# Two-layer mixer and expert kernel: 3 KB weight rows, expert slots numbered by partition, one row-maximum transpose per group, and a new order of issue

## The edit

At the start the expert weights are copied in DRAM into `w_d`, where one partition's up, gate and down parts of an expert stand in one row of 3 KB, so that a block's weights come in one transfer. Slot numbers run by partition (slot = partition x 15 + block), so fetches and stores have rows of up to 2 KB; the fetch is cut into quads of blocks with a ring of three buffers. The selection weights of `stack` are laid out over all 128 rows with zeros, `mrow` does one 128x128 transpose in place of four of 128x4, `pv` works on two key blocks at a time with a ring of three `probs` buffers, and scatter and gather are eight steps each, due 0.01 us apart. Many due times and the per-engine offsets of `LATER` (not shown, now given for nearly all kinds of step on all engines) have new values. Bookkeeping that only follows from this is left out below.

```diff
...
 WRING = 6
+XRING = 3
+PRING = 3
...
 PERIOD = 167.91
-MIX_START = 0.83
+MIX_START = 0.91
 MIX_EVERY = 5.92
-DECAYS_BEFORE = 6.46
-CROSS_BEFORE = 5.51
-FINISH_AFTER = 5.05
-UNIT_START = 4.0
+DECAYS_BEFORE = 5.86
+CROSS_BEFORE = 3.74
+FINISH_AFTER = 4.73
+UNIT_START = 4.02
 UNIT_EVERY = 9.78
 GATE_AFTER = 2.82
-DOWN_AFTER = 8.0
-XT_BEFORE = 6.51
-WEIGHTS_BEFORE = 18.6
-GATHER_AFTER = 4.73
-COMBINE_AFTER = 41.45
-YOUT_AFTER = 0.58
+DOWN_AFTER = 8.1
+XT_BEFORE = 4.68
+WEIGHTS_BEFORE = 16.02
+GATHER_AFTER = 7.39
+COMBINE_AFTER = 26.98
+YOUT_AFTER = -0.16
 NORM0_AT = 100.17
-NORMT_AFTER = 5.02
-ROUTE_AFTER = 1.38
-RANK_AFTER = 4.6
-SCATTER_AFTER = 7.81
-FETCH_AFTER = 17.09
-LAYER1_AFTER = 22.0
-NORM1_AFTER = 2.28
-ROUTE1_AFTER = 7.14
-QK_EVERY = 3.07
-SOFT_AFTER = 13.47
-STACK_BEFORE = 7.99
-PV_AFTER = 3.49
-MROW_AFTER = 6.15
-HEADS_AFTER = 2.18
-LAST_AFTER = 4.31
-
+NORMT_AFTER = 4.16
+ROUTE_AFTER = 1.67
+RANK_AFTER = 4.58
+SCATTER_AFTER = 8.0
+FETCH_AFTER = 12.99
+LAYER1_AFTER = 20.48
+NORM1_AFTER = 2.85
+ROUTE1_AFTER = 8.52
+QK_EVERY = 4.13
+SOFT_AFTER = 18.43
+STACK_BEFORE = 8.25
+PV_AFTER = 3.56
+MROW_AFTER = 3.09
+HEADS_AFTER = 2.12
+LAST_AFTER = 5.4
+SCATTER_EVERY = 0.01
+GATHER_EVERY = 0.01
+FETCH_BEFORE = 17.25
+
...
     for layer in (0, 1):
-        due[layer, "gather"] = due[layer, "yout", QUADS - 1] + GATHER_AFTER
-        due[layer, "combine"] = due[layer, "gather"] + COMBINE_AFTER
+        for i in range(2 * NT):
+            due[layer, "gather", i] = due[layer, "yout", QUADS - 1] + GATHER_AFTER + GATHER_EVERY * i
+        due[layer, "combine"] = due[layer, "gather", 2 * NT - 1] + COMBINE_AFTER
     due[1, "mixed"] = due[1, "combine"] + 1.0
...
         due[layer, "rank"] = due[layer, "route"] + RANK_AFTER
-        due[layer, "scatter"] = due[layer, "rank"] + SCATTER_AFTER
-        due[layer, "fetch"] = due[layer, "scatter"] + FETCH_AFTER
+        for i in range(2 * NT):
+            due[layer, "scatter", i] = due[layer, "rank"] + SCATTER_AFTER + SCATTER_EVERY * i
+        for m in range(QUADS):
+            due[layer, "fetch", m] = max(due[layer, "scatter", 2 * NT - 1] + FETCH_AFTER, due[layer, "xT", m] - FETCH_BEFORE)
     every = PERIOD / (NG * HG * NT)
...
             due[1, "soft", HG * g + i % HG, i // HG] = soft_at
-            if i % HG == HG - 1:
-                due[1, "pv", g, i // HG] = soft_at + PV_AFTER
+            if i % (2 * HG) == 2 * HG - 1:
+                due[1, "pv", g, i // (2 * HG)] = soft_at + PV_AFTER
         due[1, "stack", AQ, g] = max(start + every * HG * NT * g - STACK_BEFORE, due[1, "qk", AK] + 0.1)
...
         due[1, "headsT", g] = soft_at + PV_AFTER + HEADS_AFTER
-    due[1, "attnv"] = due[1, "pv", NG - 1, NT - 1] - PERIOD + 1.0
+    due[1, "attnv"] = due[1, "pv", NG - 1, 1] - PERIOD + 1.0
     due[1, "outT"] = due[1, "headsT", NG - 1] + LAST_AFTER
...
         v1 = v1_all[:, :, 0:(DK + 1) * NH].rearrange("p q (h k) -> p q h k", k=DK + 1)
-        rowmax = sb("rowmax", [P, NG, NT, HG])
-        m_hi = sb("m_hi", [HG, T], F32R)
-        m_lo = sb("m_lo", [HG, T], F32R)
-        probs = sb("probs", [P, 2, HG, T])
+        rowmax = sb("rowmax", [P, 2, P])
+        m_hi = sb("m_hi", [NT * HG, P], F32R)
+        m_lo = sb("m_lo", [NT * HG, P], F32R)
+        probs = sb("probs", [P, PRING, HG, T])
         oT = sb("oT", [P, T])
...
         expert_loads += [(xs_d[i][b * P:(b + 1) * P, :], zero_sb[:]) for i in range(2) for b in range(NB)]
-        NSET = 16
-        PLACED = 14
+        for i, parts in enumerate(((up0, gate0, down0), (up1, gate1, down1))):
+            expert_loads += [(w_d[i][:, :, 0, :], parts[0][:, 0:E, :]), (w_d[i][:, :, 1, :], parts[1][:, 0:E, :]),
+                             (w_d[i][:, :, 2, :].rearrange("p e (f c) -> p e f c", f=FT), parts[2][:, 0:E, :, :])]
+        NSET = 18
+        PLACED = 17
...
             def fetch(s):
                 n, layer = s[:2]
+                m, i = s[3], NUMBER[s]
+                count = min(4, NB - 4 * m)
                 sp.wait_ge(scattered[layer], 16 * 2 * NT * (n + 1))
-                if n > 0:
-                    sp.wait_ge(filled[MISC[layer]], fill((n - 1, layer, "xT", QUADS - 1), MISC[layer]))
-                else:
+                if n == 0:
                     sp.wait_ge(s_expert, 16 * len(expert_loads))
-                sp.dma_start(xs_sb[layer][:], xs_d[layer][:, :].rearrange("(b p) c -> p b c", p=P)).then_inc(fetched[layer], 16)
+                if i >= XRING:
+
+                    old = FETCHES[i - XRING]
+                    used = (old[0], old[1], "xT", old[3])
+                    sp.wait_ge(filled[MISC[old[1]]], fill(used, MISC[old[1]]))
+                sp.dma_start(xs_sb[:, i % XRING, 0:count, :],
+                             xs_d[layer][:, :].rearrange("(p b) c -> p b c", p=P)[:, 4 * m:4 * m + count, :]).then_inc(fetched[i % XRING], 16)
             def weights(s):
                 n, layer, _, b = s
                 i = NUMBER[s]
                 slot = i % WRING
+                if i == 0:
+                    sp.wait_ge(s_expert, 16 * len(expert_loads))
                 sp.wait_ge(place_math[layer], PLACED * (n + 1))
                 if i >= WRING:
...
                 e = sp.value_load(expert[layer][n % 2][0:1, b:b + 1], min_val=0, max_val=E - 1)
-                sp.dma_start(wbuf[:, slot, 0, :], (up0, up1)[layer][:, e, :]).then_inc(w_in[slot], 16)
-                sp.dma_start(wbuf[:, slot, 1, :], (gate0, gate1)[layer][:, e, :]).then_inc(w_in[slot], 16)
-                sp.dma_start(wbuf[:, slot, 2, :].rearrange("p (f c) -> p f c", f=FT), (down0, down1)[layer][:, e, :, :]).then_inc(w_in[slot], 16)
+                sp.dma_start(wbuf[:, slot, :, :], w_d[layer][:, e, :, :]).then_inc(w_in[slot], 16)
...
                     sp.wait_ge(gathered[layer], 16 * 2 * NT * n)
-                sp.dma_start(ys_d[layer][4 * m * P:(4 * m + count) * P, :].rearrange("(b p) c -> p b c", p=P),
+                sp.dma_start(ys_d[layer][:, :].rearrange("(p b) c -> p b c", p=P)[:, 4 * m:4 * m + count, :],
                              y_sb[:, i % 2, 0:count, :]).then_inc(y_out[i % 2], 16)
...
                     ps = room(s, misc)
-                    r = slice(32 * g, 32 * g + 32)
-                    mm(ps[:], select_sb[r, 2 * k, :], qk_hi[r, k, :], start=True, stop=False)
-                    mm(ps[:], select_sb[r, 2 * k + 1, :], qk_lo[r, k, :], start=False, stop=True).then_inc(filled[misc], 1)
+                    mm(ps[:], select_sb[:, 2 * k, g, :], qk_hi[:, k, :], start=True, stop=False)
+                    mm(ps[:], select_sb[:, 2 * k + 1, g, :], qk_lo[:, k, :], start=False, stop=True).then_inc(filled[misc], 1)
                 elif kind == "smax":
...
                     ps = room(s, misc)
-                    for q in range(NT):
-                        last = nc.tensor.transpose(ps[0:HG, q * P:(q + 1) * P], rowmax[:, g, q, :], ident_sb[:])
-                    last.then_inc(filled[misc], 1)
+                    nc.tensor.transpose(ps[:, 0:P], rowmax[:, g % 2, :], ident_sb[:]).then_inc(filled[misc], 1)
                 elif kind == "soft":
...
                 elif kind == "pv":
-                    g, k = which
+                    g, half = which
                     pe.wait_ge(emptied[MISC[1]], fill((n, 1, "attnv"), MISC[1]))
-                    last = (n, 1, "soft", HG * g + HG - 1, k)
-                    b = fills(last)[0]
-                    pe.wait_ge(emptied[b], fill(last, b))
-                    ps = room(s, VB) if k == 0 else bank[VB]
-                    for j in range(HG):
-                        last = mm(ps[32 * j:32 * j + 32, :], v1_all[:, k, (DK + 1) * (HG * g + j):(DK + 1) * (HG * g + j) + VCOLS], probs[:, k % 2, j, :],
-                                  start=k == 0, stop=k == NT - 1, skip_group_check=True)
+                    for k in (2 * half, 2 * half + 1):
+                        last = (n, 1, "soft", HG * g + HG - 1, k)
+                        b = fills(last)[0]
+                        pe.wait_ge(emptied[b], fill(last, b))
+                    ps = room(s, VB) if half == 0 else bank[VB]
+                    for k in (2 * half, 2 * half + 1):
+                        slot = (NT * (NG * n + g) + k) % PRING
+                        for j in range(HG):
+                            last = mm(ps[32 * j:32 * j + 32, :], v1_all[:, k, (DK + 1) * (HG * g + j):(DK + 1) * (HG * g + j) + VCOLS], probs[:, slot, j, :],
+                                      start=k == 0, stop=k == NT - 1, skip_group_check=True)
                     last.then_inc(pv_done, 1)
                 elif kind == "headsT":
                     pe.wait_ge(emptied[VB], fill((n, 1, "pv", which[0], 0), VB))
...
                         act.wait_ge(mrow_in, 32 * group)
-                    A(m_hi[:], ps[0:HG, :], ACT.Copy, scale=-1.0).then_inc(mhi_done, 1)
+                    A(m_hi[:], ps[0:NT * HG, 0:P], ACT.Copy, scale=-1.0).then_inc(mhi_done, 1)
                 elif kind == "soft":
...
```

(130 more changed lines are left out.)

1 line of the change is left out of this document (removed).

## The computation

```python
xn = _layernorm(x, axis=-1)
s = _L0_attn_ref(xn, ...)               # linear attention with decay (wkv), 2 heads of 64
g = _silu(_L0_ffn_ref(xn, ...))         # top 2 of 8 experts, softmax weights
x = x + s * g
xn = _layernorm(x, axis=-1)
s = _L1_attn_ref(xn, ...)               # softmax attention, 16 heads of 8
g = _silu(_L1_ffn_ref(xn, ...))         # top 2 of 8 experts, sigmoid gates, and a shared expert
x = x + s * g
```

## Baseline

| | |
|---|---|
| time, median of 3 runs | 3195.45 us (3191.62 to 3197.75) |
| profiled execution: time, span | 3193.25 us, 3191.5 us |
| TensorE matmul busy | 2711.5 us (85%) |
| VectorE busy | 1766.6 us (55%) |
| ScalarE busy | 1456.0 us (46%) |
| GpSimd busy | 985.4 us (31%) |
| mean granted TensorE clock | 0.911 |
| DMA moved | 306.25 MB in 382196 packets, mean 96 GB/s |

### Its profile

One profiled execution on the slowest core, in us unless ns is written; L12 is line 12 of the kernel. 1 busy time (PEld: TensorE's weight loads), 2 busy tenths in 40 slices (PEclk: granted clock), 3 DMA queues, 4 the chain that ended last, 5 costly groups with the idle time before them and its releaser, 6 DMA issues. The chain is left out here.

```text
span 3191.5 us, 54883 instructions
## 1 busy us (share of the span) xinstructions
PE 2711.5 (85%) x18272; PEld 1834.0 (57%) x18272; DVE 1766.6 (55%) x4227; ACT 1456.0 (46%) x2610; POOL 985.4 (31%) x1140
## 2 busy tenths in 40 slices
PE   3678888988889888898989989898898888988887
PEld 2555555665556665565656656665565566655544
DVE  3355556555556555556555555655555555555543
ACT  1224444544544454444544444454454445445454
POOL 1424231433324133231423423133232423433110
PEclk9678899989989898989989999898999989899999
DMA  4233323334233333323334233333323323332221
GB/s 123 78 95 99 103 78 99 105 99 121 73 100 114 89 102 107 103 73 99 112 91 121 82 101 103 90 104 110 113 70 107 113 80 115 97 101 83 62 71 53
DMA packets 382196, 306.25 MB, mean 96 GB/s; under 512 B 36352, under 2 KB 372960, under 8 KB 381920
## 3 DMA queue, kind: packets, MB, share of 16 engines
q1 hardware_dynamic: 365536, 269.15, 28.9%
q0 software_dynamic: 16384, 33.59, 3.7%
HBM read 247.15 MB, written 54.39 MB: 94 GB/s over the span
## 5 line engine op out<-in xcount | busy, mean ns | idle before, releaser
L1282 DVE TENSOR_REDUCE rowmax<-bank_s 128x1 f32<-128x512 f32 x1016 | 698.4, 687 | 573.0 <-PE bank_s L761 571.1
L933 ACT ACTIVATE probs<-bank_st 128x512 f32<-128x512 f32 x1016 | 605.3, 596 | 814.2 <-PE bank_st L778 808.2
L761 PE MATMUL bank_s<-ks,qs 128*128 128x512 f32 x1016 | 559.3, 550 | 176.0 <-DVE rowmax L1282 129.1
L778 PE MATMUL bank_st<-qs,ks 128*128 128x512 f32 x1016 | 438.6, 432 | 8.1 <-ACT probs L933 3.8
L761 PEld LDWEIGHTS bank_s<-ks,qs 128*128 128x128 f32 x1016 | 202.3, 199 | 419.9 <-DVE rowmax L1282 245.3
L623 PEld LDWEIGHTS bank_y<-wbuf,hid 128*128 128x128 f32 x1920 | 281.5, 214 | 70.1 <-DVE hid L1176 28.7
L623 PE MATMUL bank_y<-wbuf,hid 128*128 128x128 f32 x1920 | 297.5, 303 | 14.3 <-ACT y_sb L858 10.0
L604 PEld LDWEIGHTS bank_h<-xT_sb,wbuf 128*128 128x128 f32 x1920 | 276.4, 209 | 54.8 <-issue 28.8
L1048 POOL DMA_INDIRECT yg<-ys_d,index x256 | 245.4, 959 | 200.2 <-DMA ys_d<-y_sb 109.6
L789 PE MATMUL bank_pv<-probs,v 128*32 128x512 f32 x2048 | 305.4, 671 | 1.4 <-ACT probs L933 1.4
L997 POOL TENSOR_TENSOR xmixT<-moved,xnT 128x512 f32<-128x512 f32 x80 | 87.5, 1094 | 705.3 <-DVE moved L1206 704.7
(11 more groups left out here) (234 smaller groups left out, 3791.0 us busy)
## 6 DMA issues: line engine op xcount, KB each, us to landing
wbuf<-up SPq DMA_DIRECT2D x480, 128.0 KB, 2.2
wbuf<-gate SPq DMA_DIRECT2D x480, 128.0 KB, 2.3
wbuf<-down SPq DMA_DIRECT2D x480, 128.0 KB, 2.4
xs_sb<-xs_d SPq DMA_DIRECT2D x32, 960.0 KB, 6.1
ys_d<-y_sb SPq DMA_DIRECT2D x96, 256.0 KB
ys_d<-y_sb SPq DMA_DIRECT2D x32, 192.0 KB
x_next<-x SPq DMA_DIRECT2D x16, 256.0 KB, 3.2
x<-x SPq DMA_DIRECT2D x16, 256.0 KB, 3.0
```

The lines of the kernel that those rows point to most:

```text
L761: mm(room(s, b)[:], qs[:, slot, q * P:(q + 1) * P], ks[:, slot, j, :], start=True, stop=True).then_inc(filled[b], 1)
L778: mm(room(s, b)[:], ks[:, slot, j, k * P:(k + 1) * P], qs[:, slot, :], start=True, stop=True).then_inc(filled[b], 1)
L933: A(probs[:, k % 2, h % HG, :], ps[:], ACT.Exp).then_inc(emptied[b], 1)
L1282: v.reduce_max(rowmax[:, h // HG, q, h % HG:h % HG + 1], content(s, b)[:], AX).then_inc(emptied[b], 1)
```

## A guess before measuring

The prediction took TensorE, working 1281 of 1460 us in the middle in one fixed order, as the bound. Terms of -21 -20 -45 +30 = -56 gave about 3140 us, taken as 3150 for the uncertain order, range 3075 to 3225.

## Measured

The edit saved 5.2% of the run time.

The changed kernel took 3028.55 us, median of 8 runs (3024.37 to 3030.74), against 3193.82 us for the kernel before, measured beside it: ratio 0.9479, 95% interval 0.9469 to 0.9489, 165 us faster. The profiled execution's span is 3025.2 us with a mean granted clock of 0.944 (3191.5 us and 0.911 before).

The account below looks back on a forecast made before the run.

Parts of the forecast that it names:

- the selection products of `stack`: Products of `stack` on TensorE: they keep their 512 columns, so nothing was counted for them.
- three ways to save time: On TensorE, which bounds the middle: fewer matmuls, shorter waits of TensorE, or its clock; no size given to the clock.
- The order's waits: TensorE's waits for rowmax (129 us) and rk_odd (64 us): new order and third probs buffer save about a fifth, 45 us.
- The m_lo wait: TensorE's 41 us waiting for m_lo: the maximum's copies shrink from 512 to 128 elements a row, ending half, 20 us.
- The transposes: Row-maximum transposes: twelve of sixteen per sequence go; four took 0.60 us, one about 0.27, so 64 groups give 21 us.
- The pv products: The pv products on TensorE: only regrouped, so nothing was counted for them.
- The start: Six added 1 MB copies hold the first scatter: 6.3 MB take 62 us, half may overlap, so 30 us lost.
- That 3 KB weight rows bring nothing: Weight transfers, one per block instead of three: TensorE waited for no weights before, so nothing was counted.
- The strongest way to slower: GpSimd's runs of eight indirect transfers precede rk_odd, TensorE waits, its clock falls: 3225 us with the start's 30; slower 0.26.

## Looking back

### Why the prediction was right in direction and wrong in size

The prediction was 3150 us, a range of 3075 to 3225, and 0.66 for faster. The kernel is faster, at 3028.55 us; the gain is 165 us where I had forecast 45.

**The main cause** is time at TensorE's half clock that went away; fewer and shorter products came second. TensorE's idle time did not shrink (480 us before, 513 after); its busy time fell from 2711.5 to 2512.1 us. The granted clock rose from 0.911 to 0.944, that is from about 568 to 339 us at the half level (twice the missing share, times the span). In the steady part a sequence (the time from one VectorE instruction of the first sequence to the same one of the sixteenth, divided by 15) took 188.9 us before and 176.1 us after, and 29.6 and 13.9 us of it were at the half level. Eight gate products took 1.91 us at the half level and 1.05 us at the full one, so 15.7 us less of it are worth up to about 8 of the 12.8 us, an estimate. The other 5 us fit the products: with the changed products and transfers in the old order TensorE was busy for 5.9 us less in a sequence, at 30.0 us of half level. Fifteen times 12.8 us, less the 22 us that the start lost, comes close to the gain of 165 us.

Shown in isolation: with the selection products taken from 32 rows again, everything else unchanged, the kernel took 3086 us in two runs, at a clock of 0.934 and 0.935, and 3129 and 3130 us in two others, at 0.921; in the middle 3107 us, 79 us more. The profiled run, one of the slower, has the same idle time of 24.4 us in a sequence, 6.6 us more of busy time, and 23.4 us at the half level, which is worth up to 4.8 of the 6.6. The Trainium skill, "TensorE: Matmul & The Clock Gate", section "What's actually happening", says that throttled is the default and that activity releases the throttle, by how busy the array has been. The traces agree in that the fall looked at closely follows a wait, of 1.36 us, but equal idle time gave 23.4 us at the half level with 32-row products and 13.9 us with 128-row ones, though the latter had waited 1.57 us at the same place. Whether the rows themselves do this, or the slightly longer pair that shifts what follows (0.66 us until the next product, against 0.55), no run here separates. In the old order the 128-row products did not raise the clock: it was 0.907 to 0.914, against 0.911.

**It took both halves.** The new order on the old products gave 75 us (3120.63 us, clock 0.929), with 20.9 us at the half level in a sequence instead of 29.6. The new products and transfers in the old order gave nothing (3193.19 us, profiled clock 0.907): TensorE was busy for 5.9 us less in a sequence, but the old order, made for other steps, left it 4.7 us more idle, and the start cost 21 us. Together they gave 165.

**The step that failed** is that the selection products of `stack`, with their unchanged 512 columns, and the pv products, "only regrouped", were counted as worth nothing, and that the clock had no term in the sum. I priced the selection products by their own durations, and these indeed stayed (528 and 417 ns before, 571 and 429 ns after, at 128 rows). What they changed was above all the clock of the products behind them: undone alone, 57 to 101 us. The pv products undone alone cost 51 us. The prediction named the clock as one of three ways to save time, and then it appeared only as a risk; it brought up to 8 us a sequence, up to 120 us in the run. Nor is the 165 us a sum of single terms, since the changed products gain nothing without the new order.

**The order's waits, 45 us expected:** wrong in kind. The wait for rowmax fell from 129 to 101 us and that for ks from 38 to under 1, but the wait for rk_odd grew from 64 to 109, that for probs from 4 to 59, and that for xn of layer 1 from 6 to 43. With the order alone the same waits were 112, under 1, 100, 61 and 18 us. The order didn't take idle time away; it moved it to places where the clock fell less often (48 falls in fifteen sequences against 68), which with unchanged products cut TensorE's busy time by 4.6 us a sequence. Why the new places are better was not isolated.

**The m_lo wait, 20 us expected:** it went from 41 us to nothing, but not for the reason given, so that this term came near was luck. With the short copies in the old order it was still 42 us, with the VectorE instruction down from 671 to 272 ns. With the old copies in the new order no engine waited for m_lo any more, though that instruction still took 679 ns. The new order ended this wait, not the shorter copy.

**The transposes, 21 us expected:** the mechanism was right, the size twice too large. Three more transposes in each group cost 10.6 us, as half of the added busy time filled waits.

**The pv products, nothing expected:** wrong. One key block at a time again, the kernel took 3080 us, 51 us more. By the durations 0.21 us a pair, 128 pairs, make 27 us, by the starts of the products 18; the rest came with a lower clock (0.934 to 0.938) and another place in the order, and these two weren't told apart.

**The start, 30 us expected:** right, a little too large. The six copies held the first scatter until 58.6 us instead of 33.7. Without them the kernel took 3003.15 us, 25 us less. That 3 KB weight rows bring nothing was right too: a sequence took 176.1 us with either form. So the changed kernel would be faster still without this part of the change.

**The strongest way to slower**, GpSimd's runs of eight indirect transfers ahead of rk_odd, did occur in part: the wait for rk_odd grew by 44.5 us, and at one such place TensorE stood for 6.4 us until rk_odd came, right after a run of eight gathers. It was outweighed by the clock elsewhere.

### What to carry to other kernels

Where TensorE carries the time and its granted clock is below 1, give the clock a term of its own in the sum, and take it from the clock column: undoing the form of 256 products, whose own durations hardly differ, cost 57 to 101 us here, most of it, as far as the traces tell, by the clock of the products behind them. Compare products by the distance from one start to the next, since durations count the overlap. If a fixed order of issue and a set of products were changed together, try each alone before crediting either; here they gave 75, 2 and together 165 us. The weights' transfers, which no engine waited for, gained nothing by longer rows, but their preparation at the start was paid in full, with about 25 us.

### What was not expected of the hardware

- 256 products with 32 rows of weights instead of 128 lowered the mean granted clock from 0.944 to about 0.935 or 0.921 and lengthened the run by 57 or 101 us. At the full clock a pair of them also held TensorE longer until the next product, 0.66 us against 0.55, though the 128-row pair's mean durations are no shorter.
- With 32-row products the same program ran in two groups 43 us apart (3085.79 and 3086.07, 3128.61 and 3129.99), each with its own clock, while the changed kernel stayed within 6.4 us over eight. What decides between the groups no run here shows.
- One transfer of 384 KB with 3 KB rows landed 3.8 us after its issue, three of 128 KB with 1 KB rows 2.2 to 2.4 us each; TensorE waited 0.4 us in the whole run for the former and not at all for the latter.
